# A decoder layer on eight cores: two broadcast loads and the residual, re-cut and moved behind the placed units

## The chip, the cores and the metric

The kernel runs on the 8 cores of one Trainium2 chip. Every core runs the same program on its own data: four samples of 512 tokens, two cores to a sample. Both cores of a pair compute the first two stages for the whole sample; the last stage is split by tokens, 256 to a core. The metric is the device time of the slowest core in microseconds. A profiled execution gives the instructions, waits and transfers of each core.

## The reference

A pre-norm decoder layer, x of shape (4, 512, 512) in float32. What matters here is the first part, a state-space (Mamba-2 like) mixer; the two others stand behind it.

```
h = layernorm(x);  proj = h @ in_proj_w.T            # gate 1024 | x, B, C 1280 | dt 64
xBC = silu(conv4(proj[x, B, C]));  dt = softplus(dt + bias);  dA = dt * -exp(A_log)
# scan with 64 heads of 16 columns, state 128: decays are exp of differences of cumulative sums of dA
y = ssd(x * dt, dA, B, C) + D * x
x = x + (rmsnorm(y * silu(gate)) * norm_w) @ out_proj_w.T
x = x + quantized_gated_mlp(layernorm(x))            # per-sample weights, smooth int8
x = x + top_p_experts(layernorm(x))                  # 8 experts, silu(gate) * up -> down
```

## The kernel before

The engines are programmed separately and tied by semaphores; the order on every engine is written out by hand. Sums over tokens in the scan are cut in three levels: tiles of 128, chunks of 64 and blocks of 32 tokens. The part inside blocks of 32 needs, for every head, a 32 x 32 table of decays, exp of the difference of two cumulative sums.

The 64 heads are taken in 8 steps of 8 heads (128 columns). The loop `for i in TURN` runs i from -1 to 8 on every engine, software pipelined: in step i the engines work on heads group n = i + 1 (states, tables), c = i + 2 (convolution, differences) and y = i - 1 (gating and output). The names that matter, per step:

- The cumulative sums lie in a small scratch tensor in HBM (`cums`), written in four sets of 16 heads. `cums_in(g)` loads set g back, broadcast so that each of the 32 tokens of a block sees all 32 sums. It is four transfers of 256 KB, one for each quarter of the partitions, into half g % 2 of the tile `spread_c`; its semaphore is `cs_r[g]`, 64 when all four have landed. A set serves two heads groups: set 2 the groups 4 and 5, set 3 the groups 6 and 7.
- GpSimd's `difference(c)` (L578) subtracts; it runs in step i = c - 2 and waits for the whole set, for the placed units of group c - 2 (their source buffer is overwritten) and for a convolution (`cin`). It counts `subd`.
- ScalarE turns the difference into decays (L727, L728). VectorE's `mask(n)` (L937) multiplies two halves and counts `prd`, twice a step.
- SyncE then places the two halves, "units" 2n and 2n + 1, block by block on the diagonal of a tile in `room` that is zero elsewhere: 4 transfers of 64 KB for each unit, 8 a step (L484). TensorE's matmuls of the next step (L1466) wait for them, and so does `difference(n + 2)`.
- VectorE's step also holds three convolution instructions (L890, one input in PSUM) and the additions of the three levels (L1012, L1016, L1020) and the gate (L1024), all inputs in SBUF. TensorE's first group of the scan in a step is L1438.
- `decays_in(n)` (L427, 448 KB) loads decay tables for the two coarser levels, `wout_in` (L413, 256 KB) a part of the output projection, `weights(m)` (L438, 512 KB) expert weights. In step 6 SyncE issues the first two expert weights; ScalarE takes them (L647) ahead of its own part of step 7 (L738).
- The tile half `spread_c[:, 0]`, `xc` by its other name, later holds the residual x (1 MB). VectorE waits for it (`ld_res`) behind the scan.

SyncE issues all of these in the order of its program, and a wait on it holds everything behind it. In a step of the kernel before, the order is: decay table, set of sums (i = 0: set 2 after `subd` 2; i = 1: set 3 after `subd` 4), residual (i = 3, after `subd` 6), output projection, expert weights (i = 6), and at the end the placed units, each after its `prd`.

Of the kernel before, what the change touches and what calls it, by code (L numbers as in the profile page):

```python
# [29 lines left out]
NB = P // BL  # L30
# [46 lines left out]
def decoder_layer(nc, x, guw, guwT, dnw, dnwT, winT, conv_w, conv_b, dt_bias, a_log, d_skip,  # L77
                  norm_w, woutT, rwT, sel, gateT, upT, downT, cums, spread, out):
    with ExitStack() as ctx:
# [3 lines left out]
        def sem(name):  # L83
            return ctx.enter_context(nc.semaphore(name))
# [47 lines left out]
        xc = xin.rearrange("p (t d) -> p t d", t=TT)  # L132
# [8 lines left out]
        placed_m = [v.rearrange("p (x t h) -> p x t h", x=2, h=QH) for v in units]  # L141
        raw_win = [room[:, (4 - g) * UNIT:(4 - g) * UNIT + KD * n].rearrange("p (k n) -> p k n", k=KD)
                   for g, (_, n) in enumerate(GROUPS)]

        decays = sb("decays", [P, 2, TT * BL * QH])
# [122 lines left out]
        ld_res = sem("ld_res")  # L268
# [52 lines left out]
        subd = sem("subd")  # L321
# [81 lines left out]
        def _(sp):  # L403
# [6 lines left out]
            def wout_in(k):  # L410
                if k >= 2:
                    sp.wait_ge(wout_low, k - 1)
                sp.dma_start(wst[:, k % 2], woutT[k * P:(k + 1) * P, :]).then_inc(ld_wout[k % 2], 16)  # L413
# [1 line left out]
            def cums_out(g):  # L415
                sp.dma_start(cums[g].rearrange("t p h -> p t h"), c32[:, g]).then_inc(cs_w[g], 16)

            def cums_in(g):
                sp.wait_ge(cs_w[g], 16)
                for j in range(NB):  # L420
                    r = slice(j * BL, (j + 1) * BL)
                    src = cums[g:g + 1, :, r, :].rearrange("g t s h -> g t (s h)").to_broadcast([BL, TT, BL * QTR])
                    sp.dma_start(spread_c[r, g % 2].rearrange("p (t n) -> p t n", t=TT), src).then_inc(cs_r[g], 16)

            def decays_in(q):
                src = spread[q * QH:(q + 1) * QH, P:].unsqueeze(1).to_broadcast([QH, HD, EW])
                sp.dma_start(et[:, q % 3], src).then_inc(etd[q % 3], 16)  # L427

            def weights(m):
                e, n = divmod(m, PIECES)  # L430
                if 2 <= m < 4:

                    sp.wait_ge(*low_of(m - 2))
                if m >= SLOTS:

                    sp.wait_ge(*low_of(m - SLOTS))
                k = KD if n < 2 * NCH else 2
                sp.dma_start(stage(m).rearrange("p (k n) -> p k n", k=k), source(e, n)).then_inc(loaded[m % SLOTS], 16)  # L438
# [3 lines left out]
            sp.wait_ge(c32d, 1)  # L442
            cums_out(0)
            cums_in(0)
            cums_out(1)
            sp.wait_ge(hed, 1)
            sp.dma_start(spread, heads_e).then_inc(sp_w, 16)
            cums_in(1)
            cums_out(2)
            cums_out(3)  # L450
# [3 lines left out]
            for i in TURN:  # L454
                n, y = i + 1, i - 1
                if 1 <= n < NX:
                    if n >= 3:
                        sp.wait_ge(yd, n - 2)
                    decays_in(n)
                if i == 0:  # L460
                    sp.wait_ge(subd, 2)
                    cums_in(2)
                if i == 1:
                    sp.wait_ge(subd, 4)
                    cums_in(3)
                if i == 3:
                    sp.wait_ge(subd, 6)
                    sp.dma_start(xc, x).then_inc(ld_res, 16)
                if 1 <= n < NX - 1:
                    wout_in(n + 1)  # L470
                if i == 6:
                    sp.wait_ge(subd, NX)
                    weights(0)
                    weights(1)
                for u in (2 * n, 2 * n + 1) if 0 <= n < NX else ():
                    if u < 3:
                        sp.wait_ge(s_zero, u + 2)
                    sp.wait_ge(prd, u + 1)
                    if u >= 3:
                        sp.wait_ge(ind, u - 2)  # L480
                    v = eb[n % 2].rearrange("p (y x n) -> p y x n", y=2, x=2)[:, u % 2]
                    for j in range(NB):
                        r = slice(j * BL, (j + 1) * BL)
                        sp.dma_start(placed_m[u % 3][r, :, r].rearrange("p x t h -> p x (t h)"), v[r]  # L484
                                     ).then_inc(placed[u % 3], 16)

            sp.wait_ge(pjx, NX + 2)
            sp.wait_ge(pjg, NX)
# [346 lines left out]
        def _(dve):  # L835
# [123 lines left out]
            for i in TURN:  # L959
                n, c, y = i + 1, i + 2, i - 1  # L960
                h, e, tail = hg[y % 2], et[:, y % 3], slice(P, L)
# [102 lines left out]
                nc.vector.tensor_reduce(axt[:, tt, :], ps[:, norm_bank(tt), :].rearrange("p (k t) -> p k t", k=KD),  # L1064
                                        AX.X, ALU.max, apply_absolute_value=True).then_inc(t2r, 1)

            dve.wait_ge(ld_res, 16)
            def spread_of(tt):
                return nc.vector.bn_stats(st6[:, tt, :], xc[:, tt, :])

# [614 lines left out]
```

## Time and profile before

| | us |
|---|---|
| median of 3 runs (lowest, highest) | 488.84 (488.31, 490.39) |
| the profiled execution | 489.11 |
| its span on the slowest core, 7 | 487.6 |
| spans of cores 0 to 7 | 481.4, 486.3, 482.1, 485.5, 487.5, 482.3, 482.2, 487.6 |

| engine, core 7 | busy us (share of span) | instructions |
|---|---|---|
| TensorE | 436.1 (89%) | 3298 |
| VectorE | 339.2 (70%) | 512 |
| ScalarE | 242.6 (50%) | 325 |
| GpSimd | 89.1 (18%) | 100 |

The scan takes the stretch from about 44 to 158 us, the quantized part goes on to about 231, and the experts fill the rest, with TensorE busy nearly throughout. The time of the profiled execution includes some 1.5 us around the span. In the timelines a line is one instruction or a merged run of one kind (x8 means eight), with its start, its length, and in brackets the idle time of its engine ahead of it and what ended that.

### The profile page before, as it was taken

Reading aid. Unit: us, or ns where it says so; the run is one execution under the profiler, and the core shown is the slowest. Engines: PE = TensorE matmul, PEld = TensorE weight load, DVE = VectorE, ACT = ScalarE, POOL = GpSimd, SP = SyncE. Lnnn points to the kernel's source line nnn. Section 1 sums busy time; section 2 is a strip of 40 time slices with the busy share of each in tenths; the row PEclk is TensorE's granted clock in tenths of the full one; section 3 lists DMA queues with packets and bytes.
Section 4 is the critical chain, followed back from the end, with each engine's and each line's share of the span. In section 5 each row is a group of like instructions: output and inputs, shape, how many; then the busy total and the mean of one; then the engine's idle time right before and its main releaser. Section 6 shows DMA issues by size and latency. Waiting matters only on the chain.

```text
span 487.6 us, 9465 instructions; the slowest of 8 cores (481.4 to 487.6 us)
## 1 busy us (share of the span) xinstructions
PE 436.1 (89%) x3298; PEld 303.6 (62%) x3298; DVE 339.2 (70%) x512; ACT 242.6 (50%) x325; POOL 89.1 (18%) x100
## 2 busy tenths in 40 slices
PE   0798999999999935757999999999999999999997
PEld 0565665566664524333885885867858778587683
DVE  3677989989877879786386686573875838838131
ACT  1569556565543425652475554463553636636020
POOL 5456444545421003012600000000000000000000
PEclk9998899999999966757999999999999999999999
DMA  5976757453477922010698478475584765843001
GB/s 122 295 206 156 128 146 170 104 173 94 103 150 231 307 96 87 1 44 1 194 284 252 136 202 278 138 218 201 177 271 135 231 226 139 272 115 125 2 1 43
DMA packets 59775, 76.23 MB, mean 156 GB/s; under 512 B 6544, under 2 KB 43920, under 8 KB 59344
## 3 DMA queue, kind: packets, MB, share of 16 engines
q1 hardware_dynamic: 58576, 75.51, 53.8%
q8 instruction: 27, 0.44, 0.4%
q10 hardware_dynamic: 1152, 0.12, 0.2%
q14 instruction: 20, 0.16, 0.1%
HBM read 70.50 MB, written 0.92 MB: 146 GB/s over the span
## 4 chain that ended last, share of the span: by engine, by line
PE 63%; DVE 12%; issue 7%; ACT 6%; DMA 6%; SPq 2%; POOL 2%; DVEq 1%; POOLq 0%; ACTq 0%
PE ps L1310 18%; PE ps L1312 18%; PE ps L1311 18%; PE ps L1466 3%; DMA spread_c<-in_upT 2%; SPq L484 2%; DMA room<-decays 1%; DMA spread_c<-cums 1%; PE ps L1553 1%; DMA cums<-worka 1%; DVE win L944 1%; DVE wsc L1140 1%; PE ps L1453 1%; PE ps L1450 1%; PE ps L1535 1%
## 5 line engine op out<-in xcount | busy, mean ns | idle before, releaser
L1310 PE MATMUL ps<-bT,win 128*128 128x256 bf16 x256 | 70.1, 274 | 0.1
L1312 PE MATMUL ps<-bT,win 128*128 128x256 bf16 x256 | 70.1, 274 | 0.0
L1311 PE MATMUL ps<-cT,win 128*128 128x256 bf16 x256 | 70.1, 274 | 0.0
L1310 PE MATMUL ps<-bT,worka 128*128 128x256 bf16 x256 | 69.8, 273 | 0.0
L1311 PE MATMUL ps<-cT,worka 128*128 128x256 bf16 x256 | 69.8, 273 | 0.0
L1312 PE MATMUL ps<-bT,workb 128*128 128x256 bf16 x256 | 69.8, 273 | 0.0
L1290 DVE TENSOR_TENSOR gs<-cacc,ps 128x512 f32<-128x512 f32 x32 | 21.8, 681 | 56.6 <-ACT cacc L825 56.4
L825 ACT ACTIVATE cacc<-ps 128x512 f32<-128x512 f32 x32 | 18.8, 588 | 64.0 <-PE ps L1312 64.0
L817 ACT ACTIVATE xn<-gs 128x512 bf16<-128x512 f32 x32 | 20.1, 629 | 59.0 <-DVE gs L1290 56.7
L1293 DVE TENSOR_TENSOR spread_c<-gs,xn 128x512 bf16<-128x512 f32 x32 | 22.7, 708 | 27.0 <-ACT xn L817 27.0
L1273 DVE TENSOR_TENSOR workb<-room,worka 128x1024 bf16<-128x1024 f32 x32 | 37.4, 1221 | 2.8 <-ACT worka L647 2.8
L1466 PE MATMUL ps<-room,worka 128*32 128x128 f32 x512 | 31.3, 412 | 1.1 <-DMA room<-decays 1.1
L647 ACT ACTIVATE worka<-room 128x1024 bf16<-128x1024 f32 x32 | 31.4, 1040 | 0.0
L1273 DVE TENSOR_TENSOR win<-room,win 128x1024 bf16<-128x1024 f32 x24 | 28.1, 1220 | 2.3 <-ACT win L647 2.3
L647 ACT ACTIVATE win<-room 128x1024 bf16<-128x1024 f32 x28 | 27.6, 1041 | 2.3 <-DMA room<-in_gateT 2.3
L1310 PE MATMUL ps<-xn,win 128*128 128x512 bf16 x72 | 28.4, 394 | 0.4 <-ACT gs L721 0.4
L1311 PE MATMUL ps<-xn,win 128*128 128x512 bf16 x72 | 28.1, 390 | 0.0
L1312 PE MATMUL ps<-xn,win 128*128 128x512 bf16 x72 | 28.1, 390 | 0.0
L1310 PEld LDWEIGHTS ps<-bT,win 128*128 128x128 bf16 x256 | 25.2, 99 | 4.3 <-issue 1.0
L1311 PEld LDWEIGHTS ps<-cT,win 128*128 128x128 bf16 x256 | 25.2, 98 | 3.3
L1310 PEld LDWEIGHTS ps<-bT,worka 128*128 128x128 bf16 x256 | 25.1, 98 | 3.3
L1311 PEld LDWEIGHTS ps<-cT,worka 128*128 128x128 bf16 x256 | 25.0, 98 | 3.3
(274 smaller groups left out, 974.3 us busy)
## 6 DMA issues: line engine op xcount, KB each, us to landing
room<-in_downT SPq DMA_DIRECT2D x32, 512.0 KB, 5.1
room<-in_gateT SPq DMA_DIRECT2D x30, 512.0 KB, 4.7
room<-in_upT SPq DMA_DIRECT2D x30, 512.0 KB, 5.3
room<-in_winT SPq DMA_DIRECT2D x4, 1024.0 KB, 14.6
spread_c<-cums SPq DMA_DIRECT2D x16, 256.0 KB, 5.4
room<-decays SPq DMA_DIRECT2D x64, 64.0 KB, 2.7
et<-spread SPq DMA_DIRECT2D x8, 448.0 KB
wst<-in_woutT SPq DMA_DIRECT2D x8, 256.0 KB, 7.3
```

The source lines that it names most:

```text
L484: sp.dma_start(placed_m[u % 3][r, :, r].rearrange("p x t h -> p x (t h)"), v[r]).then_inc(placed[u % 3], 16)
L647: nc.scalar.activation(place(guh, dnh, e, n), stage(m), ACT.Copy).then_inc(w_high, 1)
L817: nc.scalar.activation(hhi[:, e % 2, 2 * c:2 * c + 2].rearrange("p c t -> p (c t)"), hf[:, u % 2], ACT.Copy).then_inc(h_high, 1)
L825: nc.scalar.activation(sgl[:, u % 2], ps[:, u % 2], ACT.Silu).then_inc(silu_done, 1)
L944: nc.vector.tensor_tensor(place(gul, dnl, 0, m), stage(m), place(guh, dnh, 0, m), ALU.subtract).then_inc(w_low_first, 1)
L1273: nc.vector.tensor_tensor(place(gul, dnl, e, n), stage(m), place(guh, dnh, e, n), ALU.subtract).then_inc(w_low, 1)
L1290: nc.vector.tensor_tensor(hf[:, u % 2], sgl[:, u % 2], ps[:, 2 + u % 2], ALU.mult).then_inc(h_done, 1)
L1293: nc.vector.tensor_tensor(hlo[:, e % 2, v].rearrange("p c t -> p (c t)"), hf[:, u % 2], hhi[:, e % 2, v].rearrange("p c t -> p (c t)"), AL ...
L1310: nc.tensor.matmul(dst, wh, mh, start=first, stop=False)
L1311: nc.tensor.matmul(dst, wh, ml, start=False, stop=False)
L1312: return nc.tensor.matmul(dst, wl, mh, start=False, stop=last)
L1466: ins = nc.tensor.matmul(ps[r, 7, tt * P:(tt + 1) * P], head, placed_m[u % 3][:, x_, :, 2 * p + a], start=(a == 0), stop=(a == 1))
```

## The change

Three things move on SyncE's queue, and are cut finer. Set 2 of the sums, four transfers ahead of the placed units of step 0, becomes two quarters behind the units of step -1 and two behind those of step 0. Set 3, four transfers ahead of the units of step 1, becomes one quarter behind the units of step 1, one behind those of step 2 and two behind those of step 3. The residual, one transfer of 1 MB in step 3, becomes two of 512 KB behind the units of steps 4 and 5. The waits for `subd` move along, and VectorE's wait for the residual counts 32 instead of 16. Nothing else changes.

```diff
-            def cums_in(g):
+            def cums_in(g, quarters=range(NB)):
                 sp.wait_ge(cs_w[g], 16)
-                for j in range(NB):
+                for j in quarters:
                     r = slice(j * BL, (j + 1) * BL)
                     src = cums[g:g + 1, :, r, :].rearrange("g t s h -> g t (s h)").to_broadcast([BL, TT, BL * QTR])
                     sp.dma_start(spread_c[r, g % 2].rearrange("p (t n) -> p t n", t=TT), src).then_inc(cs_r[g], 16)
...
                     decays_in(n)
-                if i == 0:
-                    sp.wait_ge(subd, 2)
-                    cums_in(2)
-                if i == 1:
-                    sp.wait_ge(subd, 4)
-                    cums_in(3)
-                if i == 3:
-                    sp.wait_ge(subd, 6)
-                    sp.dma_start(xc, x).then_inc(ld_res, 16)
                 if 1 <= n < NX - 1:
                     wout_in(n + 1)
...
                         sp.dma_start(placed_m[u % 3][r, :, r].rearrange("p x t h -> p x (t h)"), v[r]
                                      ).then_inc(placed[u % 3], 16)
+
+                if i in (-1, 0):
+                    sp.wait_ge(subd, 2)
+                    cums_in(2, (2 * i + 2, 2 * i + 3))
+                if i in (1, 2):
+                    sp.wait_ge(subd, 4)
+                    cums_in(3, (i - 1,))
+                if i == 3:
+                    cums_in(3, (2, 3))
+                if i in (4, 5):
+                    sp.wait_ge(subd, 6)
+                    h = slice(2 * i - 8, 2 * i - 6)
+                    sp.dma_start(xc[:, h], x[:, h]).then_inc(ld_res, 16)
...
-            dve.wait_ge(ld_res, 16)
+            dve.wait_ge(ld_res, 32)
```

## Rows read from the trace of the kernel before

**Rows 1.** Timeline of TensorE (PE), core 7: start us, us, engine, line, operation

```profile
66.04 0.91 PE L1438 MATMUL ps<-cT,workb 128*128 128x128 f32 x6 [0.24 <-DVE workb L995]
...
81.01 0.91 PE L1438 MATMUL ps<-cT,workb 128*128 128x128 f32 x6 [0.80 <-DVE workb L954]
...
94.92 0.91 PE L1438 MATMUL ps<-cT,workb 128*128 128x128 f32 x6 [0.71 <-DVE workb L954]
...
121.82 0.91 PE L1438 MATMUL ps<-cT,workb 128*128 128x128 f32 x6 [0.24 <-DVE workb L995]
```

**Rows 2.** Timeline of TensorE, core 6, steps 1 and 5

```profile
66.00 0.91 PE L1438 MATMUL ps<-cT,workb 128*128 128x128 f32 x6 [0.24 <-DVE workb L995]
...
119.80 0.91 PE L1438 MATMUL ps<-cT,workb 128*128 128x128 f32 x6 [0.24 <-DVE workb L995]
```

**Rows 3.** Timeline of GpSimd (POOL), core 7: differences of steps 1, 2 and 4

```profile
70.30 2.44 POOL L578 TENSOR_TENSOR decays<-spread_c,worka 128x1024 f32<-128x1024 f32 x1 [3.49 <-DMA room<-decays]
...
84.17 2.48 POOL L578 TENSOR_TENSOR decays<-spread_c,worka 128x1024 f32<-128x1024 f32 x1 [2.67 <-DMA room<-decays]
...
109.80 2.36 POOL L578 TENSOR_TENSOR decays<-spread_c,worka 128x1024 f32<-128x1024 f32 x1 [0.67 <-ACT cacc L675]
```

**Rows 4.** Timeline of VectorE (DVE), core 7: steps 1 and 4

```profile
66.94 2.45 DVE L890 SCALAR_TENSOR_TENSOR cacc<-ps,cw,cacc 128x511 f32<-128x511 f32 x3 [0.68 <-ACT cacc L675]
...
70.56 2.46 DVE L1020 TENSOR_TENSOR workb<-workb,et 128x256 f32<-128x256 f32 x1
...
109.27 2.45 DVE L890 SCALAR_TENSOR_TENSOR cacc<-ps,cw,cacc 128x511 f32<-128x511 f32 x3 [0.68 <-ACT cacc L675]
...
112.75 0.42 DVE L1016 TENSOR_TENSOR workb<-workb,et 128x256 f32<-128x256 f32 x1 [0.17 <-DVE workb L1012]
```

**Rows 5.** Timelines of TensorE and VectorE, core 4: step 1

```profile
67.62 0.91 PE L1438 MATMUL ps<-cT,workb 128*128 128x128 f32 x6 [0.24 <-DVE workb L995]
...
71.61 2.44 DVE L1016 TENSOR_TENSOR workb<-workb,et 128x256 f32<-128x256 f32 x1 [0.17 <-DVE workb L1012]
...
82.56 0.91 PE L1438 MATMUL ps<-cT,workb 128*128 128x128 f32 x6 [0.81 <-DVE workb L954]
```

**Rows 6.** Timeline of SyncE's issues (SPq), core 7

```profile
60.23 5.14 SPq L484 DMA_DIRECT2D room<-decays  x8
...
98.52 0.33 SPq L468 DMA_DIRECT2D spread_c<-in_x  x1
...
101.78 5.72 SPq L484 DMA_DIRECT2D room<-decays  x8
```

**Rows 7.** Windows, core 7: stretch, length, busy us of five engines, clock, DMA, GB/s

```profile
56.00:64.00 8.00, 8.00 (x84) 4.26 (x77) 7.03 (x10) 4.25 (x6) 2.24 (x3) 1.00 1.03 193
134.00:140.00 6.00, 6.00 (x65) 4.82 (x66) 4.83 (x10) 4.67 (x7) 2.35 (x4) 1.00 0.43 95
140.00:148.00 8.00, 8.00 (x70) 4.04 (x62) 6.03 (x11) 1.95 (x3) 1.27 (x1) 1.00 1.04 211
```

**Rows 8.** Issue to landing: two quarters at 73, units at 88 to 94, the residual

```profile
L423 SPq DMA_DIRECT2D spread_c<-cums x2: 311/372/432, 72.9 to 73.2; - x2
DMA to landing us min/median/max: 3.7/4.1/4.6
...
room<-decays SPq DMA_DIRECT2D x8, 64.0 KB, 2.0
...
spread_c<-in_x SPq DMA_DIRECT2D x1, 1024.0 KB, 5.8
```

**Rows 9.** Timelines of VectorE and ScalarE (ACT), core 7: step 7

```profile
143.90 0.69 DVE L988 TENSOR_TENSOR et<-et,ps 128x512 f32<-128x512 f32 x1 [1.41 <-DMA et<-spread]
...
147.48 1.06 ACT L647 ACTIVATE win<-spread_c 128x1024 bf16<-128x1024 f32 x1 [0.57 <-DMA spread_c<-in_upT]
```

**Rows 10.** Span of core 4 and its ScalarE's timeline: step 7

```profile
core 4: 487.5 us, clock 0.947
...
148.64 0.63 ACT L738 ACTIVATE room<-workb 128x512 bf16<-128x512 f32 x1 [1.09 <-DVE workb L1024]
```

## The prediction

> **What bounds the kernel now.** I read the chain of waits first: it runs through every stage, mostly on TensorE, and the experts behind the scan are bound by TensorE alone, so a microsecond lost in the scan is lost at the end. The change touches only the steps -1 to 7 of the scan; the question is which wait ends last in each step. For that I read TensorE's, GpSimd's and VectorE's timelines side by side, then SyncE's issues and their landings. The measure of a step is the distance between two starts of the line L1438 matmuls (one group a step). On the slowest core, 7, steps 1 to 4 begin at 66.04, 81.01, 94.92 and (two steps on) step 5 at 121.82 [rows 1]: step 1 takes 14.97 us, step 2 13.91, steps 3 and 4 together 26.90, so 13.45 each. On core 6 the same steps start at 66.00 and end at 119.80 [rows 2]: 53.80 in four steps, 13.45 each, nothing lost. Core 7 needs 55.78. So 1.98 us are lost on core 7, all in steps 1 and 2, and core 6 shows what a step is worth without the loss.
>
> Where it is lost: GpSimd's `difference` starts at 70.30 in step 1 after 3.49 us idle for a transfer of placed units, and at 84.17 in step 2 after 2.67 [rows 3]. VectorE's addition of 256 columns, 0.42 us where nothing is beside it, takes 2.46 when it begins in the first of those stretches; the three convolution instructions (one input in PSUM) take 2.45 together beside the difference of step 4 and 2.45 in step 1, where none ran beside them [rows 4]. So a difference under the convolution costs VectorE nothing, and one that comes later costs 2.04. Core 4 has the price on the step: one instruction of 2.44, and the step is 82.56 - 67.62 = 14.94, 1.49 more than 13.45 [rows 5].
>
> The Trainium skill (SBUF — State Buffer, Who interferes with whom) has the mechanism: a VectorE instruction with two SBUF inputs and a GpSimd one that reads SBUF exclude each other, and whichever was issued first keeps the shared port for its whole length. The rows agree as far as VectorE's side goes (2.46 for 0.42 of work). The rule's other half speaks for the change: where VectorE's addition was first, GpSimd would be the one to wait and the price of a late difference would be near 0 and the sum below would end at -1.0 instead of +0.5. That case is part of the second rival.
>
> **The change part by part.** *Third set* (2 x 2 quarters behind the units of steps -1 and 0, instead of 4 ahead of those of step 0). The units of step 0 are issued from 60.23 for 5.14 us [rows 6], so until 65.37, and land only shortly before 70.30 [rows 3], since the transfer engines are full from 56 to 64 (share 1.03) [rows 7]. Two of four quarters (0.5 of 1 MB) leave that burst: at 193 GB/s [rows 7] that is 2.7 us of queue. In a quiet queue eight units land 2.0 us after issue [rows 8], so the last would land at about 67.4 instead of 70, and the difference of step 1 would lie under the convolution, as on core 6. The other two quarters go out behind, with a whole step until the difference of step 2 wants them. *Fourth set*: its wait for GpSimd and its issues no longer stand ahead of the units of step 1, so the difference of step 2 comes on time too. Together I take all of core 7's 1.98 us [rows 1, 2]: the bounds are 0 (the units wait for something else) and 1.98 (core 6 shows nothing more to be had).
>
> *The last two quarters of the fourth set* are the price. They go out behind the units of step 3. Those end at 101.78 + 5.72 = 107.50 [rows 6]; on a core that has gained 1.98 that is 105.5. Two quarters issued one behind the other landed 3.7 and 4.6 us after their issue, 0.4 apart [rows 8], so the last lands near 105.6 + 0.4 + 4.6 = 110.6. The difference of step 4 started at 109.80 [rows 3], so it would be ready at 107.8: it now waits some 2.9 us, leaves the cover of the convolution (109.27 + 2.45 = 111.72 [rows 4], less 2.0: 109.7) and meets the additions. That is a full hit: 1.49 us [rows 5]. Bounds: 0 (the quarters land 2.9 earlier, or GpSimd waits instead) and 2.04, a hit's whole length in VectorE time (2.46 less 0.42) should the step have no slack at all. I take 1.5, core 4's own step.
>
> *The residual.* Its issue (0.33 us) at 98.52 held nobody, since the units of step 3 came at 101.78 [rows 6]; taking it away there gains 0 (bounds 0 and 0.33). The half behind step 4 lies ahead of a decay table and a weight block with steps to spare, 0 (the same bounds as loss). The half behind step 5 lies right ahead of the table of step 7 and the first two expert weights. Those are late already: VectorE waits 1.41 us for the table, ScalarE 0.57 for the second weight [rows 9], and the queue is full from 140 to 148 (1.04) though not before (0.43) [rows 7]. The whole residual landed in 5.8 us [rows 8]; less the quiet landing of 2.0 that is 3.8 of moving, 1.9 for a half. Bounds: 0.33 (only the issue, the rest in the gap before 140) and 2.5 (0.5 MB at 211 GB/s). I take 1.4 on core 7, below 1.9 because part falls in the unfilled stretch. On core 4, as slow as core 7 (487.5 against 487.6 us of span), ScalarE still idles 1.09 us behind the second weight before VectorE lets it go on [rows 10], so there only 0.3 of it counts. Which of the two is the slowest core decides between 1.4 and 0.3; I take 1.0, nearer to core 7. What follows is serial up to the experts, so the loss stays.
>
> The Trainium skill (DMA: Bandwidth & Descriptors, Anatomy of one DMA) speaks against halves: each transfer pays about 2.0 us fixed and then 436 GB/s, so two halves hold the queue no less than one whole. By its rate, an estimate, the half behind step 5 would cost 1.2 instead of 1.4, and the sum would end 0.2 lower. No row here shows a half.
>
> **The sum.** -1.98 + 1.5 + 1.0 = +0.5 us. The profiled execution took 489.11 us (span 487.6, so 1.5 lie around it), which makes 489.6; it stands 0.27 above the median of the runs shown, 488.84, so the forecast is 489.3 us. Issues are the same in number but for one more for the residual.
>
> **The rivals.**
> (1) *The late weights rule* (the other side): the half residual costs its full 2.5 us on the slowest core and the hit in step 4 its 1.5, or 2.04; with the gain of 1.98 that is +2.0 to +2.6, and 491.1 us with +2.3. It decides once the half delays the second weight by more than about 2.0 us. For it: VectorE and ScalarE of core 7 wait for exactly these transfers, and TensorE's units of step 7 sit in the same queue. Against it: the 43% load just before, and the 1.09 us of core 4.
> (2) *All gain, no hit*: the quarters of the fourth set land while the convolution still runs, or GpSimd is the one that waits, and the residual's half fits into the gap: -1.98 + 0 + 0.33 = -1.65, 487.2 us. For it: core 6 runs at 13.45 with all these transfers under way. Against it: 2.9 us of lateness worked out above, and in every late case of the trace it was VectorE that waited.
> (3) *It does not do what it says*: the units of step 0 still land late, since the table of step 1 and the weights remain in the burst; then only part of the 1.98 comes, say 0.5 (step 2's 13.91 - 13.45), and the losses stay: -0.5 + 1.5 + 1.0 = +2.0, 490.8 us. For it: a table of 448 KB and two quarters are still ahead of the units. Against it: 2.7 us of queue are gone.
>
> **How the numbers follow.** Forecast 0.5, rival 1 0.17, rival 2 0.21, rival 3 0.12. A measurement of this kernel can tell about 0.5% (2.4 us) from no change. The forecast's own range is 488.0 to 490.6, all within. Rival 2 reaches beyond -2.4 only if other cores hold more than core 6 shows, a third of it: faster 0.07. Rival 1 is beyond +2.4 in nearly half of its cases (0.08), rival 3 in a third (0.04), and 0.03 is left for the forecast with all three prices at their upper bounds: slower 0.15. The rest, 0.78, is no change that can be told. For 8 in 10 the range takes in rival 2's time and most of rivals 1 and 3: 486.8 to 491.6 us.
>
> **What would show it.** Right: L1438 of steps 1 to 3 at 13.45 us on every core; the differences of steps 1 and 2 released by ScalarE rather than by placed units; the difference of step 4 released by the transfer of the sums near 110.6 and one addition of 2.4 us beside it, step 4 about 14.9 long; the second expert weight 1 to 2 us later against the units of step 5. Wrong: an addition of 2.4 still in steps 1 or 2 (rival 3), no long addition in step 4 (rival 2), ScalarE waiting over 2.5 us for the second weight (rival 1), or a shift that begins after 165 us, where I expect none.

## The result, and the profile after

The changed kernel takes 493.05 us (median of 9), 1.007 times the kernel before, 95% interval 1.0053 to 1.0088: 3.4 us slower, with the lower end at 2.6. The forecast was +0.5 us in a range of 486.8 to 491.6, so the time lies 1.45 us above its upper end. The times of single executions of one kernel spread by as much as the effects here (490.3 to 494.0 for the changed one), as the slowest of eight cores differs from run to run; so below, a ratio is a kernel against the kernel before in the same round of runs, with its interval. A step for which no core is named is the mean of the eight cores of one profiled execution. It runs from one start of the scan's first matmuls to the next; step 7 ends with the first matmul on `total`, behind the last step.

The profiled execution took 493.05 us. Its page begins with the slowest core, which is core 3 now:

```profile
span 491.5 us, 9472 instructions; the slowest of 8 cores (485.0 to 491.5 us)
```

The next view is TensorE's timeline of core 7, the answer to [rows 1]: the starts of steps 0 to 7 (start, length, engine, line, operation, idle before).

```profile
53.28 0.83 PE L1442 MATMUL ps<-cT,workb 128*128 128x128 f32 x6
66.66 0.91 PE L1442 MATMUL ps<-cT,workb 128*128 128x128 f32 x6 [0.25 <-DVE workb L999]
80.52 0.91 PE L1442 MATMUL ps<-cT,workb 128*128 128x128 f32 x6 [0.67 <-DVE workb L958]
93.97 0.79 PE L1442 MATMUL ps<-cT,workb 128*128 128x128 f32 x5 [0.25 <-DVE workb L999]
107.41 0.79 PE L1442 MATMUL ps<-cT,workb 128*128 128x128 f32 x5 [0.25 <-DVE workb L999]
122.79 0.91 PE L1442 MATMUL ps<-cT,workb 128*128 128x128 f32 x6 [0.81 <-DVE workb L958]
136.38 0.83 PE L1442 MATMUL ps<-cT,workb 128*128 128x128 f32 x6
149.03 0.91 PE L1442 MATMUL ps<-cT,workb 128*128 128x128 f32 x6 [1.91 <-DVE workb L999]
```

Steps 1 and 2 are now 13.86 and 13.45 long, 1.57 us less together than in [rows 1]. Step 4 is 15.38 instead of 13.45, and step 6 is 12.65. What step 6 is worth undisturbed is seen on the cores that it doesn't touch: 10.57. So on this core two places lose more than one gains, and the second, with 2.32 us in steps 6 and 7 together (26.12 against 23.80), is the larger.

*Step 4.* GpSimd's differences on core 7, which answer [rows 3], then VectorE there:

```profile
68.62 2.38 POOL L582 TENSOR_TENSOR decays<-spread_c,worka 128x1024 f32<-128x1024 f32 x1 [1.20 <-DMA room<-decays]
81.47 2.33 POOL L582 TENSOR_TENSOR decays<-spread_c,worka 128x1024 f32<-128x1024 f32 x1 [0.46 <-DMA room<-decays]
...
114.20 2.62 POOL L582 TENSOR_TENSOR decays<-spread_c,worka 128x1024 f32<-128x1024 f32 x1 [6.02 <-DMA spread_c<-cums]
```

```profile
113.34 1.29 DVE L941 TENSOR_TENSOR decays<-decays,workb 128x512 f32<-128x512 f32 x2
117.28 0.29 DVE L961 TENSOR_TENSOR workb<-workb,ps 128x128 f32<-128x128 f32 x1 [2.65 <-POOL workb L561]
```

And core 5, GpSimd and VectorE:

```profile
110.14 2.56 POOL L582 TENSOR_TENSOR decays<-spread_c,worka 128x1024 f32<-128x1024 f32 x1 [3.87 <-DMA spread_c<-cums]
...
110.62 2.62 DVE L1028 TENSOR_TENSOR workb<-workb,gs 128x512 f32<-128x512 f32 x1 [0.17 <-DVE workb L1024]
```

The sums release the difference of step 4, as forecast. On core 5 it meets VectorE's last product (2.62 for what takes 0.69 on core 7), and the step is 14.87. Cores 2 and 6 show the same; on cores 0, 1 and 4 it meets a mask (L941), which takes 2.66 to 2.68. On core 7 it comes at 114.20, when the additions are through, and nothing of VectorE is slowed; the loss is another one. Behind the waiting difference stands GpSimd's state decay (L561), and VectorE's third state waits 2.65 us for that: 15.38. Core 3 has the same (2.67, 15.39).

*Step 5* is longer on three cores (0, 1 and 3), 15.38 on core 3. The windows of core 3 (stretch, length, busy time of PE, PEld, DVE, ACT, POOL, granted clock, DMA share, GB/s):

```profile
122.00:124.00 2.00, 0.93 (x5) 0.20 (x3) 2.00 (x4) 1.99 (x2) 0.58 (x1) 1.00 0.42 110
124.00:126.00 2.00, 1.12 (x8) 0.99 (x9) 2.00 (x5) 0.92 (x2) 1.62 (x3) 1.00 0.56 97
126.00:128.00 2.00, 2.00 (x13) 1.86 (x12) 1.79 (x3) 0.00 (x0) 2.00 (x2) 0.63 1.08 147
128.00:130.00 2.00, 2.00 (x10) 1.88 (x10) 1.72 (x4) 1.71 (x2) 0.56 (x1) 0.50 0.66 175
130.00:132.00 2.00, 2.00 (x31) 1.54 (x34) 1.83 (x5) 1.14 (x3) 0.68 (x1) 0.50 0.48 180
```

TensorE is busy for 2.05 of 4 us at the end of the prolonged step 4, and then the granted clock goes from 2.4 to 1.2 GHz (1.00 to 0.50) for the stretch behind. On this core the wait is paid twice. It need not be: core 7, with the same step 4, where TensorE is busy for 2.07 of 4 us, keeps a granted clock of 1.00, and its step 5 is 13.60:

```profile
119.00:121.00 2.00, 0.95 (x5) 0.22 (x3) 2.00 (x4) 1.99 (x2) 0.58 (x1) 1.00 0.42 111
121.00:123.00 2.00, 1.12 (x8) 0.99 (x9) 2.00 (x5) 0.93 (x2) 1.62 (x3) 1.00 0.51 74
123.00:125.00 2.00, 2.00 (x17) 1.81 (x17) 1.79 (x3) 0.00 (x0) 2.00 (x2) 1.00 1.08 150
```

*Steps 6 and 7.* Core 7 again, SyncE's issues, then the waits that answer [rows 9]:

```profile
134.14 1.51 SPq L489 DMA_DIRECT2D spread_c<-in_x  x1
135.75 0.63 SPq L427 DMA_DIRECT2D et<-spread  x1
136.48 0.52 SPq L438 DMA_DIRECT2D spread_c<-in_gateT  x1
137.04 2.19 SPq L438 DMA_DIRECT2D spread_c<-in_upT  x1
...
146.96 0.69 DVE L992 TENSOR_TENSOR et<-et,ps 128x512 f32<-128x512 f32 x1 [3.52 <-DMA et<-spread]
...
149.24 1.06 ACT L651 ACTIVATE win<-spread_c 128x1024 bf16<-128x1024 f32 x1 [7.90 <-DMA spread_c<-in_gateT]
151.01 1.06 ACT L651 ACTIVATE win<-spread_c 128x1024 bf16<-128x1024 f32 x1 [0.71 <-DMA spread_c<-in_upT]
```

VectorE waits 3.52 us for the table of step 7 where it waited 1.41 [rows 9]. ScalarE's wait for the second weight, the prediction's sign of rival 1 (over 2.5), is only 0.71; the delay stands ahead of the first weight, 7.90 where it was 5.48. The first expert weight takes 12.7 us from issue to landing, 9.8 before (the view of the transfers issued between 134 and 138, first line below after, second before):

```profile
spread_c<-in_gateT SPq DMA_DIRECT2D x1, 512.0 KB, 12.7
```

```profile
spread_c<-in_gateT SPq DMA_DIRECT2D x1, 512.0 KB, 9.8
```

The windows of after over the two stretches of [rows 7] show no more load ahead of 140 than before:

```profile
134.00:140.00 6.00, 6.00 (x53) 4.66 (x55) 4.81 (x11) 4.65 (x5) 2.71 (x4) 1.00 0.41 78
140.00:148.00 8.00, 7.12 (x74) 3.36 (x66) 4.48 (x7) 1.33 (x3) 1.84 (x2) 1.00 1.06 207
```

The quiet stretch is as quiet as before, 0.41 against 0.43, with half a megabyte more issued at its very start. Which pieces moved there tells why. The view of core 7's transfers from 137 to 140, first after, then before:

```profile
DMA packets 82, 0.34 MB, mean 112 GB/s; under 512 B 0, under 2 KB 0, under 8 KB 82
```

```profile
DMA packets 239, 0.43 MB, mean 142 GB/s; under 512 B 0, under 2 KB 168, under 8 KB 239
```

The 82 pieces of after are of 4 KB: two thirds of the half's 128, and nothing of the table or the weights. Before, it was the table and the weights that moved here. Ahead of that the queue was nearly empty in both, but not free: the half, issued at 134.14, moved its first piece at 137.67, and only 4 of its pieces moved before 138. It then took the place of the table, whose first piece moved at 140.70 instead of 137.26, with its issue only 0.54 later. So no gap softened the half: all that stood behind it was 2.9 us later.

### The profile page after: what moved, and what is told of

Same layout as the page of the kernel before. It is cut to its first block, busy times and chain, and to the rows that moved or that the text cites. A ratio compares the mean times of both kernels' runs of the same rounds, so it can differ in the third digit from the quotient of the medians.

```text
span 491.5 us, 9472 instructions; the slowest of 8 cores (485.0 to 491.5 us)
## 1 busy us (share of the span) xinstructions
PE 435.8 (89%) x3298; PEld 305.5 (62%) x3298; DVE 337.6 (69%) x512; ACT 242.6 (49%) x325; POOL 88.4 (18%) x100
## 4 chain that ended last, share of the span: by engine, by line
PE 58%; DVE 13%; issue 8%; DMA 7%; ACT 7%; SPq 3%; POOL 2%; DVEq 1%; POOLq 0%; ACTq 0%
PE ps L1314 18%; PE ps L1316 17%; PE ps L1315 17%; DMA spread_c<-cums 3%; DMA spread_c<-in_upT 3%; SPq L475 2%; PE ps L1470 2%; DMA cums<-worka 1%; DVE win L868 1%; PE ps L1557 1%; DVE cacc L894 1%; ACT decays L731 1%; ACT L732 1%; DVE wsc L1144 1%; DVE win L948 1%
## 5 line engine op out<-in xcount | busy, mean ns | idle before, releaser
L1314 PE MATMUL ps<-xn,win 128*128 128x512 bf16 x72 | 27.7, 385 | 0.4 <-ACT gs L725 0.4
L1315 PE MATMUL ps<-xn,win 128*128 128x512 bf16 x72 | 27.5, 383 | 0.0
L1316 PE MATMUL ps<-xn,win 128*128 128x512 bf16 x72 | 27.5, 383 | 0.0
```

The lines of the kernel that those rows point to most:

```text
L1314: nc.tensor.matmul(dst, wh, mh, start=first, stop=False)
L1315: nc.tensor.matmul(dst, wh, ml, start=False, stop=False)
L1316: return nc.tensor.matmul(dst, wl, mh, start=False, stop=last)
```

## The experiments

My theory after the result had three parts: the gain in steps 1 and 2 is real; the last quarters cost step 4 and, through the clock, step 5; the residual's second half costs steps 6 and 7. The rival: the loss belongs to the finer transfers as such, or to the stretches ahead of step 0 and behind step 7, where the profiles also differ, and not to these places.

**The residual.** First the whole residual back at its old place, all else as changed:

```diff
+                if i == 3:
+                    sp.wait_ge(subd, 6)
+                    sp.dma_start(xc, x).then_inc(ld_res, 16)
...
-                if i in (4, 5):
-                    sp.wait_ge(subd, 6)
-                    h = slice(2 * i - 8, 2 * i - 6)
-                    sp.dma_start(xc[:, h], x[:, h]).then_inc(ld_res, 16)
```

> The changed kernel with the residual fetched whole, at the place it had before (step 3, ahead of that step's units). Theory (the loss sits in two places: the late quarters of the fourth set in steps 4 and 5, and the second residual half in front of the table of step 7 and the first expert weights): steps 6 and 7 return to 10.57 and about 12.4 us on all cores (the changed kernel has 12.65 and 13.47 on core 7), VectorE's wait for the table and ScalarE's wait for the second weight fall back to 1.4 and 0.6 us on core 7; step 4 stays at 14.9 to 15.4. Time about 1 to 2 us below the changed kernel, 491 to 492. Rival (the transfers as such, or the clock ahead of step 0 and in the experts, make the loss, not these places): steps 6 and 7 may return, but the time stays within 0.5 us of the changed kernel, since the rest of the difference lies in the start and the tail.

Measured: 1.0017 (1.0005 to 1.0030), so +0.8 us where the changed kernel has +3.4; the expected 491 to 492 was too high, as I had put the residual too low again. Step 6 is 10.57 and step 7 12.4 on all eight cores; step 4 stays at 14.7 to 15.1. The rival falls for the residual. The opposite edit, the residual's halves alone in the kernel before:

> The kernel before with the residual alone changed: by halves behind the units of steps 4 and 5. Theory: steps 1 to 5 as in the kernel before (14.9 and 14 lost in steps 1 and 2 on most cores, step 4 at 13.45), steps 6 and 7 longer by 1 to 3 us together on cores 0, 1, 4, 6, 7, as the second half's 128 pieces of 4 KB hold the queue nearly as long as the whole's pieces of 8 KB; time 1 to 2.5 us above the kernel before. Rival (the half fits into the gap ahead of 140 us, and steps 6 and 7 were late because the earlier steps' end was shifted against the transfers): steps 6 and 7 within 0.4 us of the kernel before, no difference in time.

Measured: 1.0080 (1.0063 to 1.0098), +3.9 us, where 1 to 2.5 were expected. Steps 6 and 7 together are 24.49 in the mean, 23.06 before; step 6 is longer on cores 0, 1 and 6, on core 1 13.74. Core 1's VectorE and ScalarE:

```profile
147.11 0.69 DVE L990 TENSOR_TENSOR et<-et,ps 128x512 f32<-128x512 f32 x1 [4.62 <-DMA et<-spread]
...
148.20 1.06 ACT L649 ACTIVATE win<-spread_c 128x1024 bf16<-128x1024 f32 x1 [7.82 <-DMA spread_c<-in_gateT]
```

Steps 1 to 4 are those of the kernel before. So this one part, without any of the others, makes a loss as large as the whole change. Two more runs ask what it is about the half. Cut by partitions, it has 64 pieces of 8 KB where the half by columns has 128 of 4 KB:

```diff
-                    h = slice(2 * i - 8, 2 * i - 6)
-                    sp.dma_start(xc[:, h], x[:, h]).then_inc(ld_res, 16)
+                    h = slice((i - 4) * 64, (i - 3) * 64)
+                    sp.dma_start(xc[h], x[h]).then_inc(ld_res, 16)
```

> The changed kernel with the residual's halves cut by partitions: 64 pieces of 8 KB each instead of 128 pieces of 4 KB, the same bytes at the same two places. Theory (a half by columns holds the queue nearly as long as the whole, 128 pieces of about 0.33 us where the whole has 128 of about 0.4): 64 pieces of 0.4 us hold the sixteen transfer engines 1.6 us instead of 2.6, so that VectorE's wait for the table on core 7 falls by about 1 us and steps 6 and 7 together by 0.5 to 1 on the cores that were late; time 0.5 to 1 us below the changed kernel. Rival (bytes alone count): steps 6 and 7 as in the changed kernel, the time within 0.4 us of it.

Measured: 1.0081 (1.0056 to 1.0106). My guess on the pieces fell: steps 6 and 7 are 24.16, 24.04 in the changed kernel, and on core 0 the first weight takes 12.6 us to land, with 12.7 on core 7 of the changed kernel. The bytes count, or the place, not the pieces. Then the place, the second half behind the first two expert weights:

```diff
                 if i == 6:
                     sp.wait_ge(subd, NX)
                     weights(0)
                     weights(1)
+                    sp.dma_start(xc[:, 2:4], x[:, 2:4]).then_inc(ld_res, 16)
...
-                if i in (4, 5):
+                if i == 4:
                     sp.wait_ge(subd, 6)
-                    h = slice(2 * i - 8, 2 * i - 6)
-                    sp.dma_start(xc[:, h], x[:, h]).then_inc(ld_res, 16)
+                    sp.dma_start(xc[:, 0:2], x[:, 0:2]).then_inc(ld_res, 16)
```

> The changed kernel with the residual's second half issued behind the first two expert weights instead of ahead of the table of step 7. Theory (the half costs by its place): the table and the two weights are back at the times of the kernel before, step 6 at 10.57 us on all cores and step 7 at about 12.4; steps 4 and 5 as in the changed kernel; time like the changed kernel with the whole residual at its old place, 489.6 us, so 2 to 3 below the changed kernel. Rival (the first half behind the units of step 4, or the split as such, costs it): steps 6 and 7 stay 1 to 2 us long on half of the cores, time within 1 us of the changed kernel.

Measured: 1.0043 (1.0023 to 1.0063). Step 6 is 10.58 in the mean, step 7 is 12.4 on six cores, 14.01 and 13.74 on the other two. Most of the loss in step 6 was the place; the half still hurts some cores in step 7, and the time stays 1.3 us above that of the whole residual at its old place (the two intervals overlap), some of it in steps 4 and 5, which are 29.39 here and 28.63 there.

**The fourth set.** By halves, a step earlier:

```diff
-                    cums_in(3, (i - 1,))
-                if i == 3:
-                    cums_in(3, (2, 3))
+                    cums_in(3, (2 * i - 2, 2 * i - 1))
```

> The changed kernel with the fourth set by halves behind the units of steps 1 and 2 (not a quarter each behind 1 and 2 and two behind 3). Theory: the difference of step 4 no longer waits for the sums, starts within a microsecond of the place it has in the kernel before, step 4 is back at 13.45 us on every core, and step 5 at 13.6 on all of them, as TensorE doesn't idle in step 4 and its clock isn't lowered behind it (the changed kernel: 14.9 to 15.4, and up to 15.38). Steps 1 to 3 keep their 13.45. Steps 6 and 7 stay as late as in the changed kernel. Time 1.5 to 2.5 us below the changed kernel. Rival (more transfers behind the units shift the lateness on): two quarters behind step 1 delay the units of step 2, whose difference is late again, and steps 2 or 3 lose the 0.5 to 1.5 us that step 4 gains: time within 0.5 us of the changed kernel.

Measured: 1.0060 (1.0037 to 1.0082). The mechanism is shown: step 4 is 13.45 to 13.48 and step 5 13.6 on every core, and the difference of step 4 on core 7 comes after 0.66 us idle:

```profile
108.72 2.37 POOL L580 TENSOR_TENSOR decays<-spread_c,worka 128x1024 f32<-128x1024 f32 x1 [0.66 <-DMA room<-decays]
```

The time moved by less than the 1.5 to 2.5 expected, 0.5 us, well within the two intervals: what steps 4 and 5 gave back, the residual took in part, with steps 6 and 7 at 25.19 where the changed kernel has 24.04. A scan that is 1.9 us earlier has less time for the same transfers: the half goes out 0.2 to 1.3 us ahead of step 6's start here, 2.0 to 4.0 in the changed kernel.

The wait behind GpSimd's queue was tested by putting the state decay ahead of the difference in step 4 alone:

```diff
+                if c == 6:
+                    decay(n, 2)
                 if c < NX:
                     pool.wait_ge(cin, c + 3)
                     difference(c)
-                if 0 <= n < NX:
+                if 0 <= n < NX and c != 6:
                     decay(n, 2)
```

> The changed kernel with GpSimd's second state decay put ahead of the difference in step 4 alone. Theory (on cores where the sums land last, VectorE's third state waits 2.65 us because that decay stands behind the waiting difference on GpSimd's own queue): no VectorE wait for that decay; step 4 on those cores falls from 15.4 to 14.9 or below, as the hit on VectorE's additions stays or moves to the masks; on the other cores 14.9 as before. Time at most 0.5 us below the changed kernel, since the residual still holds the end. Rival (the decay comes so late itself, behind VectorE's second state, that the difference is later still): step 4 at 15 to 16 us on all cores.

Measured: 1.0058 (1.0036 to 1.0079). Step 4 is 15.01 to 15.03 on all eight cores. On core 3, which had waited 2.67, VectorE's wait is gone, and the difference hits its last instruction of the step instead (core 3, 2.62; it took 1.47 and 1.56 on cores 7 and 5 of the changed kernel):

```profile
116.91 0.27 DVE L963 TENSOR_TENSOR workb<-workb,ps 128x128 f32<-128x128 f32 x1
117.10 2.62 DVE L1038 TENSOR_TENSOR room<-workb,room 128x512 bf16<-128x512 f32 x1
```

So the queue made 0.35 of core 7's step (15.38 to 15.03), not all of the loss, and in the mean the edit gained nothing (15.04 and 15.02): a late difference is paid by whatever stands beside it.

**The gain.** Both repairs together leave the third set, and the fourth behind the units of steps 1 and 2:

> Both: the fourth set by halves behind the units of steps 1 and 2, and the residual whole at its old place; of the change the third set behind the units of steps -1 and 0 stays, and the fourth set's issue behind the units. Theory: only the gain is left, steps 1 to 5 at 13.45 (13.6) us on every core, steps 6 and 7 at 10.57 and 12.4: 1.4 to 2.0 us faster than the kernel before, near 487. Rival (the loss isn't tied to these places): between 489 and 493, no faster than the kernel before.

Measured: 1.0017 (1.0000 to 1.0034). Neither 487 nor a gain. In its profile (487.71, the fastest of its executions) steps 1 and 2 are 27.31 instead of 28.63, but steps 4 and 5 are 27.49 instead of 27.06: on two cores the *units* of step 3 now come late, which were in time before. Core 5:

```profile
111.22 2.52 POOL L579 TENSOR_TENSOR decays<-spread_c,worka 128x1024 f32<-128x1024 f32 x1 [3.40 <-DMA room<-decays]
```

The whole residual, 1 MB ahead of them, is in the way of a scan that arrives earlier. The third set by itself:

> The kernel before with the third set alone moved (halves behind the units of steps -1 and 0); the fourth set and the residual as before. Theory (the two parts of the gain are separate): step 1 13.45 to 14.4 us (14.5 to 15 before), its difference released by units that land about 1.6 us after their last issue instead of 4.9; step 2 still at 13.8 to 14.4 or longer, as the fourth set's four quarters stand ahead of the units of step 1, now joined by two quarters of the third; steps 3 to 7 as before. Time within 1 us of the kernel before. Rival (the gain of step 2 comes from the third set's move as well): step 2 at 13.45 on most cores, and the move of the fourth set gains nothing.

Measured: 1.0039 (1.0017 to 1.0061), slower by 1.9 where at most 1 was expected. Step 1 is 14.33 in the mean (14.66 before), 13.45 on two cores but 14.50 to 15.60 on five, above the 14.4 expected. Step 2 is 14.89 to 16.01, since the units of step 1 now stand behind six quarters (core 0: the difference of step 2 after 5.27 us idle):

```profile
90.43 2.66 POOL L579 TENSOR_TENSOR decays<-spread_c,worka 128x1024 f32<-128x1024 f32 x1 [5.27 <-DMA room<-decays]
```

So step 2's share of the gain needs the fourth set's move, and the third set's is no good without it. The fourth set's move by itself was not run.

Why is the gain so hard to see in the time? The step lengths have a pattern in step 0, in every kernel. Two cores of the kernel before, GpSimd's second product and VectorE's 128x2048 instruction; first core 0, then core 4 with TensorE's wait in that stretch and its windows:

```profile
49.08 1.06 POOL L562 TENSOR_TENSOR xs<-worka,dtv 128x512 f32<-128x512 f32 x1
49.19 3.10 DVE L864 TENSOR_TENSOR win<-room,win 128x2048 bf16<-128x2048 f32 x1
```

```profile
51.69 3.11 POOL L562 TENSOR_TENSOR xs<-worka,dtv 128x512 f32<-128x512 f32 x1
51.58 2.30 DVE L864 TENSOR_TENSOR win<-room,win 128x2048 bf16<-128x2048 f32 x1
```

```profile
PE ps L1450 <- POOL xs L562: 2.1, 1, 2.1
```

```profile
56.00:58.00 2.00, 2.00 (x27) 1.62 (x29) 2.00 (x2) 1.20 (x1) 1.46 (x1) 0.87 1.16 158
58.00:60.00 2.00, 2.00 (x40) 1.51 (x36) 2.00 (x3) 1.33 (x3) 0.05 (x1) 0.50 0.76 175
```

A tie of 0.11 us decides. Whichever starts first runs at its own length, and the other is held: GpSimd 3.11 for 1.06, or VectorE 3.10 for 2.30. On core 4, where GpSimd loses, TensorE waits 2.1 us for it, the granted clock falls to 0.50, and step 0 is 15.56; on core 0 it is 13.73. The clock isn't needed for that: core 0 of the version with the whole residual back waits 2.15 us in the same place, keeps 1.00 and has 15.56 as well. Nor is every long step 0 of this kind: with the third set alone, core 0 has 15.78 with GpSimd's product at 1.06. I made GpSimd win, in the kernel before and in the version of both repairs:

```diff
                 if i == 0:
+                    dve.wait_ge(x32d, 2)
                     win_split(3)
```

> The kernel before, with one wait added: VectorE's instruction of 128x2048 in step 0 begins only when GpSimd's second product of that step is done. Theory (which core is slowest is drawn by a tie in step 0: where VectorE's instruction starts about 0.1 us ahead of GpSimd's product, GpSimd takes 3.1 us instead of 1.06, TensorE waits 2.1 us for it and its granted clock falls, so step 0 takes 15 to 17 us instead of 13.4 to 14.2, as on 3 of 8 cores of the kernel before): step 0 is 13.4 to 14.4 us on all cores, GpSimd's product always 1.06, and the time falls by 0.5 to 1.5 us. Rival (step 0 is longer where the clock is low for other reasons): step 0 keeps its spread of 13.4 to 17, time unchanged.

> The third set as in the changed kernel, the fourth by halves behind the units of steps 1 and 2, the residual whole at its old place, and the same added wait in step 0. Theory (the gain of 1.5 us in steps 1 and 2 is real on every core, and the comparison of slowest cores hid it, since the slowest was one that lost the tie in step 0): steps 0 to 2 together 40.3 to 41.5 us on every core against 42.6 to 44.6 in the kernel before, mean span 1.5 to 2.5 us lower, time 1.5 to 2.5 us below the kernel before and 1.2 to 1.5 below the kernel before with the wait alone. Rival (the gain is taken back behind step 3): steps 1 and 2 gain, but the time equals that of the kernel before with the wait alone within 0.5 us.

Measured: 0.9988 (0.9972 to 1.0003) and 0.9983 (0.9959 to 1.0008); neither is clear of no change, and between the two no difference can be told. GpSimd's product is 1.05 or 1.06 on all sixteen cores. Step 0 is 13.4 to 14.1 on seven of eight cores of the first (15.79 on core 0, where TensorE was busy 1.83 of 4 us ahead and its granted clock fell without that wait) and 13.4 to 14.6 on all of the second. Steps 0 to 2 are 42.27 and 41.54: the gain is 0.73 us, half of what I expected, and steps 4 and 5 take 0.49 of it back (27.10 and 27.59). The part of my theory that put a gain of 1.5 on *every* core falls. With a short step 0, step 1 still loses: 14.23 in the mean, its difference after 1.70 us idle on core 7 and 2.10 on core 5, for units whose issue ended 1.6 us before. On most cores with a long step 0 the units catch up, and step 1 is 13.45.

**A version that beats both.** If the place decides, the residual's halves belong behind the units of steps 3 and 4, where the next transfers have a step to spare:

```diff
-                if i in (4, 5):
+                if i in (3, 4):
                     sp.wait_ge(subd, 6)
-                    h = slice(2 * i - 8, 2 * i - 6)
+                    h = slice(2 * i - 6, 2 * i - 4)
```

Run with the fourth set by halves behind steps 1 and 2, with and without the added wait:

> Third set as in the changed kernel, fourth by halves behind the units of steps 1 and 2, the residual by halves behind the units of steps 3 and 4 (a step earlier than in the changed kernel), and VectorE's 128x2048 instruction of step 0 behind GpSimd's product. Theory (each transfer costs by what stands right behind it: behind the units of steps 3 and 4 only a decay table and a weight block with steps to spare): no wait of step 4's difference for units or sums, step 4 at 13.45 us and steps 6 and 7 at 10.57 and 12.4 on all cores; time 0.5 to 1.5 us below that of the version with the whole residual ahead of step 3's units, so 486.5 to 487.5, 1.2 to 2.2 below the kernel before. Rival (a shorter scan only meets the next full stretch of the queue): the units of steps 4 or 5 are late instead, or the experts' weights; time as the kernel before within 1 us.

> The same without the added wait in step 0. Theory: steps 3 to 7 as in the version with the wait; step 0 at 15 to 17 us again on about half of the cores; where it is, step 1 is 13.45, where it is 13.4 to 14.2, step 1 keeps 0.3 to 1.0 us of its loss, so that the sum of steps 0 to 2 is 41 to 42 us on the short cores and 42.5 to 44 on the long ones. Time 487 to 489, between the kernel before and the version with the wait. Rival (the split of steps 0 and 1 isn't bound to the order of VectorE and GpSimd): no such pairing.

Measured: 0.9975 (0.9961 to 0.9989) and 0.9980 (0.9963 to 0.9996), 1.2 and 1.0 us faster than the kernel before. Both keep the finer transfers, so the rival that these cost by themselves falls. Neither can be told from the kernel before with the added wait alone (0.9988). Step 4 is 13.44 to 13.49, steps 5 and 6 13.6 and 10.57 on all sixteen cores; step 7, expected at 12.4, is 12.92 to 13.23 on three cores with the wait. The difference of step 4 on core 7 with the wait:

```profile
109.84 2.36 POOL L580 TENSOR_TENSOR decays<-spread_c,worka 128x1024 f32<-128x1024 f32 x1 [0.64 <-ACT cacc L677]
```

The pairing of steps 0 and 1 held on most cores without the wait: 15.56, 15.70 and 17.01 go with 13.44 or 13.45, and 13.38 to 14.31 with 13.81 to 14.56, but core 1 has 15.60 with 14.08 and core 5 14.20 with 13.45.

The steps in one table, means of eight cores in us; the last column is the time against the kernel before by the ratio.

| Kernel | steps 0-2 | 4 and 5 | 6 and 7 | behind 7 | time |
|---|---|---|---|---|---|
| before | 43.06 | 27.06 | 23.06 | 326.7 | |
| changed | 42.29 | 28.96 | 24.04 | 327.5 | +3.4 |
| residual as before | 42.90 | 28.63 | 22.96 | 326.6 | +0.8 |
| fourth set earlier | 42.31 | 27.06 | 25.19 | 327.0 | +2.9 |
| both of these | 41.66 | 27.49 | 23.01 | 326.5 | +0.8 |
| residual halves alone | 43.50 | 27.20 | 24.49 | 327.4 | +3.9 |
| halves behind 3 and 4, GpSimd first | 41.41 | 27.06 | 23.21 | 326.9 | -1.2 |
| halves behind 3 and 4 | 42.21 | 27.06 | 23.01 | 326.4 | -1.0 |

The steps are of one execution each, and those of "fourth set earlier" (489.50 us) and "both of these" (487.71) are the fastest of their versions, so these two rows are better than their times. In the mean span of the eight cores, over all executions that the ratios take, "both" equals the kernel before (484.5 and 484.6 us), and "fourth set earlier" is 2.3 above it (486.9).

## Why the prediction was wrong, step by step

**The residual's second half: the step that failed.** It was put at 1.4 on core 7, 0.3 on core 4 and 1.0 in all, with 2.5 as the upper bound. In the changed kernel steps 6 and 7 grew by 2.32 on core 7 and 1.58 on core 4. The mean, 0.98, meets the 1.0 by luck: five cores lost 0.90 to 2.32, and the late step 4 hid a part (with step 4 in time the mean is 2.13). Taking the split away is worth 2.6 us of time beside the late fourth set (3.4 less 0.8), 2.1 without it (2.9 less 0.8), and adding it alone costs 3.9. Two things were wrong in it. The stretch of 0.43 ahead of 140 [rows 7] was read as room; but of what is issued at 134 hardly anything moves before 138, and from there the half pushed the table and the weights back by its whole length. The first expert weight lands 2.9 us later after its issue (12.7 against 9.8), the upper bound and more. And the margin of 1.09 us on core 4 [rows 10] was set against the weights alone, while the table of step 7 stands right behind the half: in the changed kernel core 4's VectorE waits 2.04 us for the table, where it had not waited, and its step 6 went to 11.16 and step 7 to 13.38. Rival 1, the late weights, named this place with 2.5, and its 491.1 was the nearest of the four times, though still 2 us short.

The Trainium skill (DMA: Bandwidth & Descriptors, Anatomy of one DMA) gives, for a transfer on GpSimd's path, about 2.0 us fixed and bytes at 436 GB/s, which made the estimate of 1.2 us for a half. The transfers here are SyncE's, and the trace differs: the measured delay of 2.9 is more than twice that, nearer to what the 207 GB/s of the full stretch give (512 KB, 2.5).

**What stands behind step 7** is 326.4 to 326.9 us in the versions without the late half and 327.0 to 327.6 in those with it (some 0.8 in the mean). I expected no shift behind 165 us. Most of it arises ahead of the experts: their first matmul comes 70.82 us behind step 7 in the kernel before and 71.55 in the changed one, and from there to the end it is 255.84 and 255.95. The spread of single cores there is over 1 us; the cause was not followed.

**Step 4: size right, the mechanism on six cores, the timing not.** 1.5 was forecast; the mean went from 13.45 to 15.04, 1.59, and putting the quarters earlier took all of it away. The last quarter was to release the difference near 110.6; on core 7 it came at 114.20, 7.7 us behind the last unit's issue (100.78 + 5.74 = 106.52) where I had counted 5.0 (and 110.6 less 107.8 is 2.8, not 2.9). On no core is it an addition that is held: on six it is a product or a mask, on the two slowest, 3 and 7, none. Not in the forecast: the decay queued behind the waiting difference, which I had to name by my own rule of asking what stands behind a waiting instruction (0.35 on core 7), and the clock that fell behind the stalled step on three cores, 0.32 in step 5 in the mean and 1.77 on core 3.

The rule of the Trainium skill (SBUF — State Buffer, Who interferes with whom), that whichever of VectorE and GpSimd was issued first keeps the port, had been held to VectorE's side alone ("in every late case of the trace it was VectorE that waited"). The trace agrees with both sides: in step 0 of the kernel before GpSimd is the one that takes 3.11 for 1.06. I had read steps 1 to 4 only.

**The gain: half of it.** Core 7 did gain 1.57 of the 1.98 in steps 1 and 2, and over all cores these went from 28.63 to 27.19. But steps 0 to 2 went from 43.06 to 42.29, 0.77; with the tie out of the way the gain was 0.73. The yardstick was wrong. Core 6 [rows 2] has 13.45 in four steps since its step 0 had been longer: it starts at 48.85 and step 1 at 66.00, so 17.15 us, 3.8 more than core 7's 13.37.

```profile
48.85 1.06 PE L1438 MATMUL ps<-cT,workb 128*128 128x128 f32 x4
```

The loss had been paid there already, and the units had time to land. What rival 3 said of step 1 is thus half true: the units of step 0 are still late on cores with a short step 0, by 1.20 us on core 7 where it was 3.49 [rows 3]. The working that they land at about 67.4 was near (the difference began at 68.62, in a step that began 0.62 later than in [rows 1]); that this is early enough was not.

**The sum with measured terms** from the profile: -0.77 + 1.59 + 0.32 + 0.98 (steps 6 and 7) + 0.83 (behind 7) = 2.9, beside +0.65 at the start of step 0, which no version shows consistently. It stands against 3.4 by the ratio (2.6 to 4.3).

Open: whether the third set's move itself lengthens step 0 (15.10 against 14.43 here, 13.85 and 13.87 against 14.10 with the wait) or the tie merely fell that way. Step 4's price shows as 0.5 us in one pair of times (3.4 and 2.9) and not at all in the other (0.8 and 0.8), with intervals of about 0.8 either way. In the mean span of the eight cores it is 0.5 in the first pair (487.4 and 486.9) and 1.1 in the second (485.7 and 484.5), so there the slowest core hides it.

## What to carry to other kernels

A transfer costs by what stands right behind it in the queue: put a movable one where its followers have a step to spare, and count its bytes in full where they are late already; a quiet stretch just behind the issue is not room (here 4 of 128 pieces had moved 3.9 us after the issue). Before one core serves as the measure of "no loss", take its steps from a point ahead of the disturbance, as a loss may be parked in the step before. A stage that comes earlier meets the next burst earlier, so each move has to be priced with the transfers behind it at their new relative place.

## What the runs showed of the hardware that I had not expected

A tie of 0.11 us between a VectorE and a GpSimd instruction moves a step by 1.8 us (13.73 or 15.56), by the stall of 2.1 us it leaves on TensorE. A stall need not lower the clock: after 2.05 busy us of 4 the granted clock fell to 0.50 on core 3, after 2.07 it stayed at 1.00 on core 7. A *late* table can protect a step: where VectorE waited for the table in step 0 before its 128x2048 instruction, GpSimd went first (core 5 of the kernel before: a wait of 1.16 us, GpSimd's product 1.06). Halves in 128 pieces of 4 KB and in 64 pieces of 8 KB cost the same (24.04 and 24.16 us for steps 6 and 7).
